# Probabilities times v with v as the stationary operand, in six layers of local attention

## What was changed

The product with v has v stationary (64 keys x 64 channels) and moves the probabilities (64 keys x 32 queries), so channels come out on the partitions. Two banks, one for each u, are filled together for a half of the heads; ScalarE copies each of them straight into `attnT`. The buffer `attn`, the 16 transposes and four of the eight copies of a step are gone. The ring of `bank_a` has 26 fills a step instead of 30. That is no multiple of 3, so a name now has a fixed bank, and the wait of a fill is worked out from the last fill of the same bank.

```diff
+        self.slots = {name: i % 3 for i, (name, _) in enumerate(stage_names)}
...
+    def needed(self, step, name, after=None):
+
+        places = [self.last_in_bank(step, name)]
+        if after is not None:
+            places.append(self.names(step.t).index(after))
+        places = [p for p in places if p is not None]
+        return self.before(step.t) + max(places) + 1 if places else None
...
-                      + [("O0", 1), ("O2", 1), ("O1", 1), ("OT0", 1), ("O3", 1), ("OT2", 1), ("y2T", 3)]
-                      + [("OT1", 1), ("OT3", 1)])
+                      + [("O00", 1), ("O01", 1), ("O10", 1), ("O11", 1), ("y2T", 3)])
...
-                bank = fill_a(s, f"O{i}", after="PT3")
-
-                nc.tensor.matmul(bank[:, 0:2], ident_b[:, :], ident_b[:, 0:2], start=True, stop=True)
-                for hp in range(4 * half, 4 * half + 4):
-                    for h2 in range(2):
-                        h = 2 * hp + h2
-                        for win in range(4):
-                            u, ph = divmod(win, 2)
+                banks = [fill_a(s, f"O{half}{u}", after="PT3") for u in range(2)]
+
+                nc.tensor.matmul(banks[1][:, 0:2], ident_b[:, :], ident_b[:, 0:2], start=True, stop=True)
+                for j in range(4):
+                    hp = 4 * half + j
+                    for a in range(2):
+                        for ph in range(2):
                             src = (v if ph else v_back)[pair.par]
-                            last = nc.tensor.matmul(
-                                bank[32 * win:32 * win + 32, DH * (h - 8 * half):DH * (h - 8 * half + 1)],
-                                probT[ph][64 * u:64 * u + 64, hp, 32 * (2 * h2 + a):32 * (2 * h2 + a) + 32],
-                                src[64 * u:64 * u + 64, a, DH * h:DH * (h + 1)],
-                                start=True, stop=True)
-                last.then_inc(a_filled, 1)
+                            col = P * j + 64 * a + 32 * ph
+                            for u in range(2):
+                                for h2 in range(2):
+                                    h = 2 * hp + h2
+                                    last = nc.tensor.matmul(
+                                        banks[u][64 * h2:64 * h2 + 64, col:col + 32],
+                                        src[64 * u:64 * u + 64, a, DH * h:DH * (h + 1)],
+                                        probT[ph][64 * u:64 * u + 64, hp, 32 * (2 * h2 + a):32 * (2 * h2 + a) + 32],
+                                        start=True, stop=True)
+                last.then_inc(a_filled, 2)
...
                 if runs(back1):
                     times_v(s, back1, 0)
-                    times_v(s, back1, 2)
                 project_next(0)
+                project_next(1)
                 if runs(back1):
                     times_v(s, back1, 1)
-                    transpose_attn(s, 0)
-                project_next(1)
-                if runs(back1):
-                    times_v(s, back1, 3)
-                    transpose_attn(s, 2)
                 project_next(2)
                 if runs(back3):
                     ffn_down(s)
-                if runs(back1):
-                    transpose_attn(s, 1)
-                    transpose_attn(s, 3)
                 project_next(3)
...
-            def copy_attn(s, i):
...
+            def copy_attnT(s, half, u):
+                bank = filled(s, f"O{half}{u}")
+                tokens = attnT[:, 4 * half:4 * half + 4, :].rearrange("p j (a u q) -> p j a u q", a=2, u=2)
+                nc.scalar.activation(tokens[:, :, :, u, :], bank[:, :].rearrange("p (j a q) -> p j a q", j=4, a=2),
+                                     ACT.Copy).then_inc(a_free, 1)
...
                 if runs(back1):
-                    copy_attn(s, 0)
-                    copy_attn(s, 2)
+                    copy_attnT(s, 0, 0)
+                    copy_attnT(s, 0, 1)
                 square(new, 0)
-                if runs(back1):
-                    copy_attn(s, 1)
-                    copy_attnT(s, 0)
                 square(new, 1)
                 if runs(back1):
-                    copy_attn(s, 3)
-                    copy_attnT(s, 2)
+                    copy_attnT(s, 1, 0)
+                    copy_attnT(s, 1, 1)
                 square(new, 2)
```

More of the change, by code:

```diff
@@ L52, in __init__, with names_of_step, last_in_bank @@
         self.full = len(stage_names)
-        assert self.full % 3 == 0
+        self.slots = {name: i % 3 for i, (name, _) in enumerate(stage_names)}
+    def names_of_step(self, t):
+        return [n for n, _ in self.stage_names] if isinstance(t, int) and MAX_LAG <= t < PAIRS else self.names(t)
+    def last_in_bank(self, step, name):
+        names, slot = self.names(step.t), self.slots[name]
+        start, t = 0, step.t
+        found = [i for i in range(names.index(name)) if self.slots[names[i]] == slot]
+        while not found:
+            t = t - 1
+            if isinstance(t, int) and t < -1:
+                return None
+            names = self.names_of_step(t)
+            start -= len(names)
+            found = [start + i for i in range(len(names)) if self.slots[names[i]] == slot]
+        return found[-1]
+    def needed(self, step, name, after=None):
[4 more added lines that the diff above has]
+        return self.before(step.t) + max(places) + 1 if places else None
     def names(self, t):
@@ L70, in at @@
     def at(self, step, name):
[L72 to L76, removed]
+        return self.slots[name], self.before(step.t) + self.names(step.t).index(name)
 class Step:
@@ L163, in local_layers @@
         probT = [sb(f"probT{i}", [P, HP, P]) for i in range(2)]
-        attn = sb("attn", [P, 2, INNER])
         attnT = sb("attnT", [P, HP, PAIR])
@@ L357, in fill_d @@
             def fill_d(s, name):
[L358 to L361, removed]
+                needed = ring_d.needed(s, name)
+                if needed is not None:
+                    pe.wait_ge(d_free, needed)
+                return bank_d[ring_d.slots[name]]
             def fill_a(s, name, after=None):
[L366 to L372, removed]
+                needed = ring_a.needed(s, name, after)
+                if needed is not None:
+                    pe.wait_ge(a_free, needed)
+                return bank_a[ring_a.slots[name]]
             def transpose_x(s):
@@ L406, in transpose_probs, with times_v @@
                     last.then_inc(a_filled, 1)
-            def times_v(s, pair, i):
-                a, half = divmod(i, 2)
-                if i == 0:
+            def times_v(s, pair, half):
+                if half == 0:
                     pe.wait_ge(v_back_in[pair.par], 48 * (pair.k + 1))
-                bank = fill_a(s, f"O{i}", after="PT3")
-                nc.tensor.matmul(bank[:, 0:2], ident_b[:, :], ident_b[:, 0:2], start=True, stop=True)
-                for hp in range(4 * half, 4 * half + 4):
-                    for h2 in range(2):
-                        h = 2 * hp + h2
-                        for win in range(4):
-                            u, ph = divmod(win, 2)
-                            src = (v if ph else v_back)[pair.par]
-                            last = nc.tensor.matmul(
-                                bank[32 * win:32 * win + 32, DH * (h - 8 * half):DH * (h - 8 * half + 1)],
-                                probT[ph][64 * u:64 * u + 64, hp, 32 * (2 * h2 + a):32 * (2 * h2 + a) + 32],
-                                src[64 * u:64 * u + 64, a, DH * h:DH * (h + 1)],
-                                start=True, stop=True)
-                last.then_inc(a_filled, 1)
+                banks = [fill_a(s, f"O{half}{u}", after="PT3") for u in range(2)]
[4 more added lines that the diff above has]
+                        for ph in range(2):
+                            src = (v if ph else v_back)[pair.par]
+                            col = P * j + 64 * a + 32 * ph
[8 more added lines that the diff above has]
+                last.then_inc(a_filled, 2)
             def transpose_qk(s, pair, i):
@@ L435, in transpose_qk @@
                     last = nc.tensor.transpose(bank[:, P * j:P * (j + 1)], qk_rot[:, a, col:col + P], ident[:, :])
[L436 to L443, removed]
                 last.then_inc(a_filled, 1)
@@ L472, in times_wo @@
                     pe.wait_ge(wo_in, 16 * (s.f + 1))
-                pe.wait_ge(a_free, ring_a.at(prev(s), "OT3")[1] + 1)
+                pe.wait_ge(a_free, ring_a.at(prev(s), "O11")[1] + 1)
                 bank = fill_a(s, "yT")
@@ L722, in step @@
                                          bias=small[:, SMALL["b2"]:SMALL["b2"] + 1]).then_inc(a_free, 1)
-                if runs(back1):
-                    copy_attnT(s, 1)
-                    copy_attnT(s, 3)
                 square(new, 3)
```

## The computation

```python
def local_attention(q, k, v):
    b, h, n, d = q.shape
    w = WINDOW
    nw = n // w
    ...
    sim = jnp.einsum('bhwie,bhwje->bhwij', bq, bk2) * QK_SCALE
    sim = jnp.where(mask, -jnp.finfo(sim.dtype).max, sim)
    attn = jax.nn.softmax(sim, -1)
    out = jnp.einsum('bhwij,bhwje->bhwie', attn, bv2)
    return out.reshape(b, h, n, d)

def attn_layer(x, Wqkv, qs, ksc, Wo):
    ...
    out = local_attention(q, k, v)
    out = out.transpose(0, 2, 1, 3).reshape(b, n, INNER)
    return out @ Wo
```

## The kernel as it stood

| | us |
|---|---|
| median of 3 runs | 5035.57 (5034.55 to 5038.77) |
| profiled execution | 5033.9, span 5032.1 |
| busy: PE / ACT / DVE / POOL | 4258.0 / 2870.9 / 2925.1 / 3317.2 |
| stretch 3000 to 4000 us: PE / ACT / DVE / POOL busy | 879.70 / 613.80 / 582.26 / 822.14 |
| granted TensorE clock in that stretch | 0.97 |

### Profiler output for the unedited kernel

One profiled execution on the slowest core, in us unless ns is written; L12 is line 12 of the kernel. 1 busy time (PEld: TensorE's weight loads), 2 busy tenths in 40 slices (PEclk: granted clock), 3 DMA queues, 4 the chain that ended last, 5 costly groups with the idle time before them and its releaser, 6 DMA issues. The chain is left out here.

```text
span 5032.1 us, 165624 instructions
## 1 busy us (share of the span) xinstructions
PE 4258.0 (85%) x68354; PEld 2963.6 (59%) x68806; DVE 2925.1 (58%) x4217; ACT 2870.9 (57%) x4801; POOL 3317.2 (66%) x1514
## 2 busy tenths in 40 slices
PE   5878878688888888888888888888888888888884
PEld 2434444366666666666666666666666666666663
DVE  6565665565655565556555655565556555655564
ACT  2534445356665666666656666666666566655662
POOL 0000000588788888888788888888888888888882
PEclk9988989799999999999999999999999999999997
DMA  0000000222222222222222212222222122212222
GB/s 26 3 14 15 3 15 2 59 55 65 60 53 61 65 60 53 61 65 60 53 61 65 60 53 61 65 60 53 61 65 60 53 61 65 60 53 61 65 60 76
DMA packets 284570, 259.23 MB, mean 52 GB/s; under 512 B 122871, under 2 KB 258508, under 8 KB 271148
## 3 DMA queue, kind: packets, MB, share of 16 engines
q1 hardware_dynamic: 283820, 248.14, 18.3%
HBM read 117.63 MB, written 29.77 MB: 29 GB/s over the span
## 5 line engine op out<-in xcount | busy, mean ns | idle before, releaser
L790 DVE TENSOR_TENSOR products<-bank_d,table 128x1024 f32<-128x1024 f32 x772 | 937.6, 1215 | 787.5 <-ACT sq L606 751.9
L910 POOL TENSOR_TENSOR products<-products 128x2048 f32<-128x2048 f32 x192 | 870.5, 4534 | 373.7 <-DVE products L790 373.6
L915 POOL TENSOR_TENSOR rnorm<-clamped,minus_half 128x32 f32<-128x32 f32 x192 | 1044.1, 5438 | 16.0
L393 PE MATMUL bank_d<-w_qkv,xT 128*128 128x512 f32 x1544 | 832.0, 632 | 9.9 <-DVE products L790 8.5
L606 ACT ACTIVATE sq<-bank_d 128x512 f32<-128x512 f32 x772 | 467.8, 606 | 531.5 <-PE bank_d L393 521.6
L788 DVE TENSOR_REDUCE ss<-sq 128x16 f32<-128x1024 f32 x386 | 469.6, 1217 | 455.4 <-ACT sq L606 455.4
L933 POOL TENSOR_TENSOR qk_rot<-products,rnorm 128x2048 f32<-128x2048 f32 x192 | 695.4, 3622 | 14.9 <-POOL rnorm L915 14.0
L877 POOL MEMSET ident<- 128x128 f32 x1 | 0.2, 205 | 915.2 <-POOLq L1051 915.2
L462 PE MATMUL scores<-kT,qT 64*32 64x64 f32 x24576 | 424.2, 218 | 141.9 <-issue 79.5
L940 POOL TENSOR_TENSOR prob<-prob,inv_sum 128x1024 f32<-128x1024 f32 x192 | 365.0, 1901 | 261.8 <-DVE inv_sum L770 261.8
L435 PE MATMUL bank_a<-ident,qk_rot 128*128 128x128 f32 x3072 | 423.5, 293 | 116.5 <-issue 107.7
(11 more groups left out here) (160 smaller groups left out, 7647.4 us busy)
## 6 DMA issues: line engine op xcount, KB each, us to landing
v_back<-v SPq DMA_DIRECT2D x96, 768.0 KB, 5.4
w_qkv<-in_Wqkv_dram SPq DMA_DIRECT2D x25, 1024.0 KB, 5.0
v_back<-v SPq DMA_DIRECT2D x192, 128.0 KB, 5.5
w_qkv<-in_Wqkv_dram SPq DMA_DIRECT2D x25, 512.0 KB, 5.2
xs<-x_layers SPq DMA_DIRECT2D x194, 64.0 KB, 2.0
w_o<-in_Wo_dram SPq DMA_DIRECT2D x24, 512.0 KB, 5.8
xr<-x_layers SPq DMA_DIRECT2D x96, 128.0 KB, 3.1
x<-x SPq DMA_DIRECT2D x96, 128.0 KB, 1.8
```

Source lines behind the costliest of these rows:

```text
L393: nc.tensor.matmul(bank[:, :], xT[:, P * a:P * (a + 1)], w_qkv[:, col:col + 512], start=True, stop=True).then_inc(d_filled if i < 8 else a ...
L790: nc.vector.tensor_tensor(products[:, a, head:head + 8, :, :].rearrange("p h r (o d) -> p h r o d", o=2), bank[:, :].rearrange("p (h r d) ...
L910: link(nc.gpsimd.tensor_tensor(products[:, a, :, 0, :], products[:, a, :, 0, :], products[:, a, :, 1, :], ALU.add))
L915: link(nc.gpsimd.tensor_tensor(rnorm[:, a, :], clamped[:, a, :], minus_half[:, :], ALU.pow))
```

## On the chip

New time over old: 0.9413, so faster.

The changed kernel takes 4742.93 us (4738.7 to 4743.8), the kernel before in the same comparison 5037.17 us: a ratio of 0.9413 with a 95% interval of 0.9397 to 0.9429, 294 us less. The profiled execution spans 4741.6 us.

A forecast was written before the change was run, and what follows sets the result against it. A chain over GpSimd, TensorE and VectorE was taken to bound the step; removed transposes and copies, less the two-bank wait, were to save 2.2 us in each of 96 steps, 211 us, giving 4825 us (range 4730 to 4950).

The forecast's parts named there:

- the chain sets the step: Loop over GpSimd, TensorE and VectorE through xn and the last early projection bounds the 39.7 us step; savings between shorten it.
- Each step gains 2.2 us: In the path from xn to the last early projection: last product 2 to 2.7 us earlier, counted as 2.2 us.
- The transposes were counted with 2.4 us a step: On TensorE, between xn and the last early projection: removing 16 transposes takes away 2.4 us each step.
- GpSimd's table step hides nothing: GpSimd's table every fourth step takes 4.7 us, but TensorE is late there anyway, so all 96 steps gain.
- filling two banks at once costs 0.6 us: First half of the products with v waits for the last v projection's bank to be copied: about 0.6 us lost.
- wider weight loads at half the pace: Products with v: 64-column loads double 55 ns to 110 ns, step grows 1.4 us, about 5160 us; slower had chance 0.09.

## Review

### Why the prediction was right in its direction and short in its size

The prediction was 4825 us in a range of 4730 to 4950, faster with a chance of 0.88; measured were 4743 us against 5037. The direction and the range held, the gain was 294 us instead of 211. That closeness flatters it: one term was too large, and one as large as it was missing.

**The main cause.** The measured gain is two things of like size. By itself the change shortens a step by 1.43 us: steps in which TensorE has no standstill take 38.57 us before and 37.14 after, 96 x 1.43 = 137 us if every step gains as much. With padding ahead of the loop of the kernel before that leaves it as little standstill as the changed kernel has, it takes 4875 us, 132 more than the changed one. The other 157 us come from where the instruction stream happens to be cut into the blocks of 256 instructions in which it is fetched.

TensorE stood still for 7.80 us in a round of four steps, waiting for nothing that the profile shows (no releaser), and does so for 3.66 us now, nine tenths of them without one. With other places of the loop's head, four for each kernel, a us of standstill goes with 1.3 us of round in the kernel before (160.24 to 169.53 us for 3.56 to 10.58) and with 1.7 in the changed one (154.32 to 169.42 for 3.66 to 12.61), so the 4.14 us saved in each of 24 rounds are 130 to 169 us. It is more than the standstill itself because TensorE's clock falls to the lower of its two levels (granted clock 0.50) in nearly all standstills of over 2 us or right behind them, for 10.4 us a round before and 4.2 now: by an estimate up to 3.1 us a round, 75 us, beside 99 us of standstill.

That this is where the blocks fall, and not what the change computes, is shown by the places of the standstills, which lie multiples of 256 instructions apart, and by runs that add only padding, tiny matmuls into a bank that nothing reads yet, ahead of the loop: with 108 instructions of it the changed kernel took 5084 us, 1.1% slower than the kernel before, and with 256, a whole block, 4740 us again. Over four places of the loop's head, 64 instructions apart, the changed kernel takes 4926 us in the mean (5084, 5003, 4743, 4876) and the kernel before 4996 (5037, 5095, 4979, 4875). So at a random place the change is worth some 70 us, 1.4%; it was measured at the changed kernel's best place of four, 183 us under its mean, and from a place of the kernel before that is 41 us over its own.

**That the chain sets the step which runs from xn (the normalised tokens, from GpSimd to TensorE) over the last early projection of q and k, VectorE and GpSimd: right.** In steps without a standstill it is the same chain after the change, TensorE still waits 1.65 us for xn, and the step is shorter by what TensorE saves between xn and that projection.

**Each step gains 2.2 us: too large, 1.43 measured.** I read the path in one step of the kernel before, which took 22.83 us from xn to the projection and 20.38 after, 2.45 us less, as forecast. But that step held a standstill of 0.88 us in the products with v, which many steps don't have: it took 39.66 us where one without takes 38.57, and without it the path is 1.57 us shorter. The transposes were counted with 2.4 us a step, their busy time; but a matmul's busy time goes on to its drained end, and from start to start they took 109 ns each, 1.7 us for 16.

**The missing term.** I had the standstills before me, 2.83 and 2.66 us at the loop's head with nothing that released them, and a step of 49.6 us in each round, and used that lateness only to say that TensorE is late there anyway. The prediction puts at nothing what the change does to instruction fetching, without a reason. I never asked whether removing 16 transposes a step would move them, although it takes away instructions ahead of the loop and in it.

**GpSimd's table step hides nothing: right for the round, not for the step.** The step with the table stayed at 39.7 us, GpSimd's own time without a pause. What TensorE saves in it shows in the next one, where it had been late: that one takes 39.9 us, and 42.5 in the kernel before with the padding that leaves it like standstills, 2.6 us more and not 1.4.

**That filling two banks at once costs 0.6 us: about right.** The products with v now wait 0.47 us for the copy of the last v chunk.

**The strongest other way, wider weight loads at half the pace (5160 us): it didn't happen.** The 64 matmuls of a half take 2.10 us where 64 took 2.27 (3030.21 to 3032.48). A weight load of 64 columns takes 135 ns against 107 ns for 32, and those 28 ns don't show in the pace of the matmuls. The Trainium skill, page "TensorE: Matmul & The Clock Gate", section "LDWEIGHTS (loading the stationary operand)", has P / 1.2 ns for P columns. By that the trace agrees in the difference, 27 ns for 32 columns more, and not in the whole: 64 columns would take 53 ns, where the records show 135. The changed kernel did become slower than before in one run, but by instruction fetching, which I hadn't named as a rival.

What stays open: the exact worth of the change at equal fetching. 1.5 us a step at equal standstills and 1.43 in clean steps agree, 137 us in all, while the mean over places gives 70, because the changed kernel stands still more on average (8.8 us a round against 7.2). Whether that is due to its tighter stream of small matmuls or to the four places sampled wasn't tried. The mean itself is rough: with the first boundary at like distances behind the loop's head (10 and 17, 60 and 61, 125 and 125, 190 and 189 instructions) the changed kernel was 47 us slower, 92 us faster, 236 us faster and 1 us slower. Why one crossing of a block boundary costs 4 us and another nothing isn't shown either.

### What to carry to other kernels

In a loop of thousands of TensorE instructions with stretches of small matmuls, any change in the number of instructions, even ahead of the loop, can move the time by several per cent through the places where the fetched blocks of 256 instructions meet. So compare two versions at several paddings ahead of the loop (none, 64, 128, 192 instructions) before you credit a change with its time, and use the padding as a free knob: the kernel before went from 5037 to 4875 us by 42 tiny matmuls executed once. Before you size a term from one step, look for idle time put down to "issue" in it, and take a step that has none; and size what leaves a stream of matmuls from start to start (1.7 us here), not by its busy time (2.4 us).

### What the runs showed of the hardware that I had not expected

- TensorE stood still for 2.1 to 3.3 us behind the jump back of its loop in the kernels as they are, and for 5.0 us in the median with the changed kernel's first block boundary 60 instructions behind the jump's target. A boundary 10 to 17 instructions behind the target gave a second standstill of 1.8 to 2.9 us; with one about 122 instructions behind it there was none.
- Away from the jump, crossing a boundary was free where the 256 instructions before it had taken over 6.1 us, but not always where they had gone faster: up to 5.8 us in the products with v.
- A us of standstill went with 1.3 to 1.7 us of round. All 65 stretches at a granted clock of 0.50 in the rounds of the two kernels began in a standstill or within 1.5 us behind one; they lasted 3.4 or 6.8 us.
- Products with 64 stationary columns and 32 moving ones ran at the pace of 32 stationary and 64 moving: 2.10 and 2.27 us for 64 matmuls.
